# Contiguous stationary operands and two-graph units in the recurrent cell of a graph block

## The diff under test

The tiles that serve as stationary operands (h_hi, h_lo, nmp_hi, nmp_lo, conv_hi, conv_lo) and the PSUM results that they are copied from now keep the order (graph, node), so that each graph's 128 columns are contiguous. Where the convolution needs the order (node, graph), the reordering moves: h_f and a1_f are written by ScalarE from a strided read, and conv_high and conv_low read conv_f with stride. The separate copy h_g now has the order of PSUM, and h_low subtracts from it in place of h_f. In the steady pairs the cell runs as four units of two graphs; the next pair's second aggregate goes ahead of the first unit, and its first aggregate ahead of the third. ScalarE's and VectorE's queues follow: the gates of unit 0 come before those of unit 1, nmp_high and nmp_low of half 1 come first. On GpSimd the first reciprocal roots go ahead of two bias loads, and that of pair 1 ahead of the wait for the gate bias.

```diff
+        def nmp_count(t, k):
+            return 2 * t + (k if t < 2 else 1 - k) + 1
         def nmp_half(t, k):
...
         def by_graph(ap):
...
             return ap.rearrange("p (n b) -> p b n", b=GB)
+        def by_node(ap):
+            return ap.rearrange("p (b n) -> p n b", b=GB)
 
         def blocks(first, last):
...
 
+            norm_rstd(0, 0, slice(0, GB))
+            norm_rstd(1, 0, slice(GB, PB))
             pool.dma_start(bias_row[:, 0:D], b_msg.partition_broadcast(N)).then_inc(bias_in, 16)
             pool.dma_start(bias_row[:, D:D + NSE], b_se.partition_broadcast(N)).then_inc(bias_in, 16)
-            norm_rstd(0, 0, slice(0, GB))
-            norm_rstd(1, 0, slice(GB, PB))
             for i in range(2):
...
                 pool.tensor_tensor(bn_rstd[:, col], bn_rstd[:, col], halves[:, col], ALU.pow).then_inc(bn_rstd_ready, 1)
+            norm_rstd(2, 1, slice(0, PB))
             pool.wait_ge(gate_bias_in, 16 * 4)
...
                                ).then_inc(gate_bias_ready, 1)
-            for t in range(1, NP):
+            for t in range(2, NP):
                 norm_rstd(t + 1, t, slice(0, PB))
...
                 wait(act, msg_done, 3 * s)
+                wait(act, hlo_ready, 2 * (s - 1) + k + 1)
                 for b in range(k * GB, (k + 1) * GB):
...
             def h_copies(t, k):
                 h_columns(t, k)
-                h_by_graph(t, k)
+                h_flat(t, k)
 
             def h_columns(t, k):
...
                 act.wait_ge(hT_done, 2 * t + k + 1)
+                act.activation(h_hi[p][:, half(k)], bank[B_F[k]][:, :], ACT.Relu).then_inc(hhi_ready, 1)
+                act.activation(h_g[k], bank[B_F[k]][:, :], ACT.Relu).then_inc(hg_ready, 1)
+            def h_flat(t, k):
+                act.wait_ge(hT_done, 2 * t + k + 1)
                 wait(act, h_added, 2 * (t - 1))
-                act.activation(h_f[p][:, half(k)], bank[B_F[k]][:, :], ACT.Relu).then_inc(hf_ready, 1)
-                act.activation(h_hi[p][:, half(k)], bank[B_F[k]][:, :], ACT.Relu).then_inc(hhi_ready, 1)
-
-            def h_by_graph(t, k):
-                act.wait_ge(hT_done, 2 * t + k + 1)
-                act.activation(h_g[k].rearrange("p (b n) -> p b n", b=GB), by_graph(bank[B_F[k]]), ACT.Relu
-                               ).then_inc(hg_ready, 1)
+                act.activation(h_f[t % 2][:, half(k)].rearrange("p (n b) -> p n b", b=GB), by_node(bank[B_F[k]][:, :]), ACT.Relu
+                               ).then_inc(hf_ready, 1)
 
             def conv1_out(t, k):
...
                 wait(act, sums_ready, 4 * t)
-                act.activation(a1_f[:, 0:4, k, blocks(0, VN)],
-                               conv1_bank(t, k)[:, :].rearrange("p (r w) -> p r w", r=4), ACT.Relu, bias=bn_shift[:, 0:1], scale=bn_scale[:, 0:1]).then_inc(a1f_ready, 1)
+                act.activation(a1_f[:, 0:4, k, blocks(0, VN)].rearrange("p r (v b) -> p r v b", b=GB),
+                               conv1_bank(t, k)[:, :].rearrange("p (b r v) -> p r v b", b=GB, r=4), ACT.Relu, bias=bn_shift[:, 0:1], scale=bn_scale[:, 0:1]).then_inc(a1f_ready, 1)
 
             def a1_high_sums(t):
...
             def edges(t, k):
                 act.wait_ge(dist_done, 2 * t + k + 1)
-                wait(act, nmp_done, 2 * (t - 1) + k + 1)
+                if t > 0:
+                    act.wait_ge(nmp_done, nmp_count(t - 1, k))
                 act.activation(edge_m[k][:, :], bank[dist_banks(t)[k]][:, :], ACT.Exp).then_inc(edge_ready, 1)
...
             def nmp_high(t, k):
-                act.wait_ge(nmp_done, 2 * t + k + 1)
+                act.wait_ge(nmp_done, nmp_count(t, k))
                 act.activation(nmp_hi[nmp_half(t, k)][:, :], nmp_bank(t, k)[:, :], ACT.Copy).then_inc(nmphi_ready, 1)
...
             def g_scaled(s):
...
             def conv_high(s, k):
                 act.wait_ge(convf_ready, 4 * s + 3 + k)
-                act.activation(conv_hi[:, half(k)], conv_f[:, half(k)], ACT.Relu).then_inc(convhi_ready, 1)
+                act.activation(conv_hi[:, half(k)].rearrange("p (b n) -> p b n", b=GB), by_graph(conv_f[:, half(k)]), ACT.Relu
+                               ).then_inc(convhi_ready, 1)
 
             def gate_seed(s, b):
...
                 conv1_out(0, 0)
-                h_by_graph(0, 0)
+                h_flat(0, 0)
                 conv1_out(0, 1)
-                h_by_graph(0, 1)
+                h_flat(0, 1)
                 weights_high("g")
...
                 h_nodes(0, 0)
+                h_nodes(0, 1)
                 gates_rz(0, 0)
...
                 gate_n(0, 1)
-                h_nodes(0, 1)
                 edges(1, 0)
...
                 a1_high_sums(1)
+                x_normed(2, 0)
                 gates_rz(0, 2)
-                x_normed(2, 0)
+                x_normed(2, 1)
                 gate_n(0, 2)
                 nmp_high(1, 0)
-                x_normed(2, 1)
                 nmp_high(1, 1)
                 gates_rz(0, 3)
-                h_by_graph(2, 0)
-                h_by_graph(2, 1)
+                h_flat(2, 0)
+                h_flat(2, 1)
                 h_columns(2, 0)
...
                 h_nodes(s, 0)
-                h_nodes(s, 1)
+                if s > 1:
+                    h_nodes(s, 1)
                 conv_high(s, 0)
...
                     a1_high_sums(t)
+                    nmp_high(t, 1)
                     a1_high_phases(t)
-                if s + 2 < NP:
-                    x_normed(s + 2, 0)
                 gates_rz(s, 0)
-                gates_rz(s, 1)
+                if s == 1:
+                    h_nodes(s, 1)
                 if ahead:
...
                 gate_n(s, 0)
-                if ahead:
-                    nmp_high(t, 0)
+                gates_rz(s, 1)
+                if s + 2 < NP:
+                    x_normed(s + 2, 0)
                 gate_seed(s, GB + 2)
...
                 if ahead:
-                    nmp_high(t, 1)
+                    nmp_high(t, 0)
                 if s + 2 < NP:
...
             def h_low(t, k):
                 p = t % 2
-                dve.wait_ge(hf_ready, 2 * t + k + 1)
+                dve.wait_ge(hg_ready, 2 * t + k + 1)
                 dve.wait_ge(hhi_ready, 2 * t + k + 1)
-                dve.tensor_tensor(h_lo[p][:, half(k)], h_f[p][:, half(k)], h_hi[p][:, half(k)].bitcast(F32),
+                dve.tensor_tensor(h_lo[p][:, half(k)], h_g[k], h_hi[p][:, half(k)].bitcast(F32),
                                   ALU.subtract).then_inc(hlo_ready, 1)
...
             def phase_sums(t):
...
             def nmp_low(t, k):
-                dve.wait_ge(nmphi_ready, 2 * t + k + 1)
+                dve.wait_ge(nmphi_ready, nmp_count(t, k))
                 i = nmp_half(t, k)
...
             def residual(s, e):
                 dve.wait_ge(t_ready, s + 1)
+                dve.wait_ge(hf_ready, 2 * s + 2)
                 if s == 0:
...
             def conv_low(s, k):
                 dve.wait_ge(convhi_ready, 2 * s + k + 1)
-                dve.scalar_tensor_tensor(conv_lo[:, half(k)], conv_f[:, half(k)], 0.0,
-                                         conv_hi[:, half(k)].bitcast(F32), ALU.max, ALU.subtract
+                low, high = (ap[:, half(k)].rearrange("p (b n) -> p b n", b=GB) for ap in (conv_lo, conv_hi))
+                dve.scalar_tensor_tensor(low, by_graph(conv_f[:, half(k)]), 0.0, high.bitcast(F32), ALU.max, ALU.subtract
                                          ).then_inc(convlo_ready, 1)
...
             def n_hidden(s, u):
...
 
-            def gates(s):
-                n_gate_in(s, 0)
-                n_gate_in(s, 1)
-                z_side(s, 0)
-                z_side(s, 1)
-
             def second_pair():
...
                 parity_part(1, 1)
+                x_stats(3, 0)
+                x_stats(3, 1)
+                x_moments(4, 4 * PB, slice(0, PB))
                 conv_out(1, 1, 0)
...
                 conv_low(1, 1)
-                x_stats(3, 0)
-                x_stats(3, 1)
-                x_moments(4, 4 * PB, slice(0, PB))
                 a1_low_sums(2)
+                nmp_low(2, 1)
+                n_gate_in(1, 0)
                 a1_low_phases(2)
-                gates(1)
+                z_side(1, 0)
+                n_side(1, 0)
+                n_gate_in(1, 1)
+                z_side(1, 1)
                 nmp_low(2, 0)
-                n_side(1, 0)
-                nmp_low(2, 1)
                 n_side(1, 1)
...
                     a1_low_sums(t)
+                    nmp_low(t, 1)
+                n_gate_in(s, 0)
+                if ahead:
                     a1_low_phases(t)
-                gates(s)
+                z_side(s, 0)
+                n_side(s, 0)
+                n_gate_in(s, 1)
+                z_side(s, 1)
                 if ahead:
                     nmp_low(t, 0)
-                n_side(s, 0)
-                if ahead:
-                    nmp_low(t, 1)
                 n_side(s, 1)
...
```

(23 more changed lines are left out.)

## What the kernel has to compute

```python
h = relu(layernorm(x))                       # 64 x 128 nodes x 128
c = relu(bn1(conv1(h)))                      # 1 tap, 128 -> 128 channels
x_conv = relu(bn2(conv2(c)) + h)             # 17 taps along the nodes
s = h @ w_se.T + b_se                        # 3 numbers per node
A = exp(-|s_n - s_m|^2) * adj
x_nmp = A @ relu(h @ w_msg.T + b_msg)        # aggregated messages
gi = concat(x_conv, x_nmp) @ w_ih.T + b_ih   # 3 gates x 128
gh = h @ w_hh.T + b_hh
r, z = sigmoid(gi_r + gh_r), sigmoid(gi_z + gh_z)
out = x + (1 - z) * tanh(gi_n + r * gh_n) + z * h
```

## Where the time went without the edit

| what | value |
|---|---|
| time, median of 3 runs | 350.38 us (349.63 to 350.75) |
| profiled execution, its own time | 349.96 us |
| span of its core | 348.0 us |
| busy: PE / PEld / DVE / ACT / POOL | 321.0 / 312.8 / 271.3 / 225.3 / 25.0 us |
| the same as shares of the span | 92% / 90% / 78% / 65% / 7% |
| weight load for a 17-tap matmul (contiguous), mean | 189 ns |
| weight load for a cell matmul (every fourth element), mean | 326 to 334 ns |
| cell matmuls, nine groups of 64, mean | 399 to 426 ns |
| mean granted TensorE clock | 0.988 of full speed |

### One profiled run, no edit

The page is one execution under the profiler, slowest core; times in us unless marked ns, Lnnn a source line. Parts: engine busy times, 40 slices in busy tenths (PEclk is TensorE's granted clock), DMA queues, the critical chain, the costliest instruction groups (busy, mean ns, idle before and its releaser), DMA issues.

```text
span 348.0 us, 6301 instructions
## 1 busy us (share of the span) xinstructions
PE 321.0 (92%) x2110; PEld 312.8 (90%) x2110; DVE 271.3 (78%) x713; ACT 225.3 (65%) x457; POOL 25.0 (7%) x34
## 2 busy tenths in 40 slices
PE   4987588989896999999999999999999999999993
PEld 4876577979895999999999999999999999999992
DVE  6599997868976688986798598877898688665365
ACT  1666786796585558785679658765879559537131
POOL 6100200200003000200020000200020000000000
PEclk9899999999998999999999999999999999999999
DMA  6990087090094101930075103830094100010001
GB/s 139 260 212 19 1 193 171 32 211 2 0 217 118 31 2 30 211 101 24 0 168 141 57 2 90 173 101 3 2 210 102 36 16 2 1 47 15 2 4 57
DMA packets 28835, 27.87 MB, mean 80 GB/s; under 512 B 2538, under 2 KB 20468, under 8 KB 28676
## 3 DMA queue, kind: packets, MB, share of 16 engines
q1 hardware_dynamic: 27848, 27.01, 33.8%
q0 software_dynamic: 96, 0.07, 0.5%
q10 hardware_dynamic: 860, 0.40, 0.4%
HBM read 23.27 MB, written 4.19 MB: 79 GB/s over the span
## 4 chain that ended last, share of the span: by engine, by line
PE 70%; issue 13%; SPq 4%; ACT 4%; DMA 3%; POOL 2%; DVE 2%; ACTq 0%; POOLq 0%; DVEq 0%
PE banks L1326 12%; PE banks L1327 11%; PE banks L1328 11%; PE banks L1193 9%; PE banks L1194 9%; PE banks L1195 9%; DMA hidden_bias<-in_L_gnn_b_hh 3%; PE banks L1319 3%; PE banks L1276 3%; SPq L298 2%; POOL rstd L373 1%; SPq L305 1%; PE banks L1248 1%; ACT x_norm L435 1%; PE banks L1299 1%
## 5 line engine op out<-in xcount | busy, mean ns | idle before, releaser
L1193 PE MATMUL banks<-a_hi,w_hi 128*128 128x248 f32 (+2 forms) x328 | 93.1, 284 | 6.8 <-DVE w_lo L943 4.2
L1194 PE MATMUL banks<-a_lo,w_hi 128*128 128x248 f32 (+2 forms) x328 | 91.1, 278 | 0.0
L1195 PE MATMUL banks<-a_hi,w_lo 128*128 128x248 f32 (+2 forms) x328 | 91.0, 278 | 0.0
L1193 PEld LDWEIGHTS banks<-a_hi,w_hi 128*128 128x128 f32 x328 | 61.9, 189 | 8.6 <-issue 6.7
L1194 PEld LDWEIGHTS banks<-a_lo,w_hi 128*128 128x128 f32 x328 | 61.9, 189 | 0.5
L1195 PEld LDWEIGHTS banks<-a_hi,w_lo 128*128 128x128 f32 x328 | 61.8, 188 | 0.0
L563 ACT ACTIVATE place<-banks 128x512 f32<-128x512 f32 (+1 forms) x33 | 19.0, 580 | 37.1 <-PE banks L1328 36.4
L890 DVE SCALAR_TENSOR_TENSOR place<-place,banks 128x256 f32<-128x256 f32 (+1 forms) x33 | 13.6, 412 | 31.0 <-ACT place L563 30.8
L558 ACT ACTIVATE banks<-gate_bias 128x512 f32<-128x512 f32 x64 | 35.2, 598 | 0.6 <-DVE place L896 0.5
L373 POOL TENSOR_TENSOR rstd<-var_eps,halves 128x8 f32<-128x8 f32 (+1 forms) x9 | 15.3, 1702 | 213.5 <-DVE var_eps L742 213.5
L1326 PE MATMUL banks<-w_hi,h_hi 128*128 128x384 f32 x64 | 27.3, 426 | 3.4 <-ACT banks L558 3.4
(11 more groups left out here) (154 smaller groups left out, 781.0 us busy)
## 6 DMA issues: line engine op xcount, KB each, us to landing
adj_in<-in_adj SPq DMA_DIRECT2D x64, 256.0 KB, 6.2
place<-in_x SPq DMA_DIRECT2D x32, 64.0 KB, 2.4
out<-x_slot SPq DMA_DIRECT2D x32, 64.0 KB
out<-place SPq DMA_DIRECT2D x30, 64.0 KB
x_slot<-in_x SPq DMA_DIRECT2D x28, 64.0 KB, 2.2
place<-in_L_gnn_conv_w SPq DMA_DIRECT2D x1, 1088.0 KB, 9.0
place<-in_L_gnn_w_ih SPq DMA_DIRECT2D x1, 384.0 KB, 7.8
x_slot<-in_x ACTq DMA_DIRECT2D x4, 64.0 KB, 2.4
```

The costliest lines, as they stand in the source:

```text
L1193: pe.matmul(out, w_hi[:, mat, :], hi, start=start, stop=False)
L1194: pe.matmul(out, w_hi[:, mat, :], lo, start=False, stop=False)
L1195: final = pe.matmul(out, w_lo[:, mat, :], hi, start=False, stop=stop)
```

## On the chip

Faster: a run takes 5.5% less time than it did.

The changed kernel takes 332.14 us (median of 4 runs, 328.47 to 333.14) where the kernel before takes 350.56 us beside it: ratio 0.945, 95% interval 0.937 to 0.953. The profiled execution took 331.48 us, with a span of 329.5 us. Of the four executions the one with the highest mean clock (0.986) was the shortest; the others stood at 0.965 to 0.970, where the profile before had 0.988.

A forecast was written before the change was run, and what follows sets the result against it. TensorE was taken as the bound, its cell limited by strided weight loads. Gains of 11.5 (steady), 2.5 (pair 1), 3.5 (last) and 2 (first) make 19.5, less 0.5 for strides: about 331 us, with shorter waits 329, range 318 to 339.

The forecast's parts named there:

- The mechanism: In the cell, strided weight loads set the pace; contiguous operands save about 0.058 us on each of 576 matmuls, 34 us.
- The steady pairs: Five steady iterations each keep about 2.3 of 4.2 us saved, after waits for conv_lo and seeds: 11.5 us.
- The chain: In the cell, first half of conv_lo ready at about 4.4 us, PE's work done after 3.0: wait about 1.4 us.
- The seeds: Third and fourth units' seeds hang on first and second units' gates, through ScalarE's and VectorE's queues: some 0.5 us more.
- The head: At the kernel's start: 2.5 us gained in pair 1 and 2 in the first, where weights are still being prepared.
- The rival: VectorE and ScalarE pay for the stride, waits at each unit exceed 4.2 us per iteration: about 353 us; slower 0.04.

The follow-up runs named there:

- the layout alone: The kernel before with only contiguous operands and their reads and writes; cell, queue order and GpSimd stay as they were: 340.23 us, ratio 0.968.

## Review

### Why the forecast of the time held, and its distribution over the pairs did not

**The mechanism was right.** The cell's matmuls were held by the load of a stationary operand whose columns lay 16 bytes apart. With contiguous columns their starts went from 0.234 to 0.175 us apart, which is what 384 moving columns take by the measure of the same kernel's 512- and 256-column matmuls (0.23 and 0.12 us); with the new order kept and the stride put back they were 0.23 again. Over 576 matmuls that is 34 us, and where nothing else stood in the way it arrived whole: the cell with its neighbours in pair 6 went from 18.77 to 14.60 us. The Trainium skill (Advanced Engine Details and Errata, section "SBUF Cachelines") states that SBUF has lines of 16 bytes and that a pattern with another line at each access pays a penalty; the traces agree, with the cell's weight loads at 326 to 334 ns strided and 199 to 207 contiguous.

**The steady pairs were the step that failed.** The forecast let each of five pairs keep about 2.3 of 4.2 us, 11.5 in all, with a wait of 1.4 us for the low part of the convolution's result and 0.5 for seeds. Pairs 2 to 5 kept 0.34 us each, pair 6 its 4.2. In pairs 2 to 5 PE stood 2.2 us for conv_lo, and then took 3.7 us for twelve matmuls of the cell that take 2.1 at full clock (1.6 us more): together 3.8 of the 4.2 us. The three parts of it:

- The chain was mis-sized. Its start was where the forecast had it, behind 2.5 us of statistics in VectorE's queue. But the forecast took conv_high and conv_low at their old length and put 0.5 us for all strided accesses of the kernel, while reading conv_f with 16 bytes between elements took ScalarE from 624 to 1116 ns and VectorE from 688 to 1084 ns a half. With that read alone made contiguous, which leaves the values in the wrong order for the cell, the wait fell from 2.2 to 1.4 us, a pair from 37.7 to 35.8, and the kernel took 320.96 us. The reordering had moved a cost from TensorE's load to two engines that stand on the path to TensorE's next wait.
- The statistics made it a wait at all. Moved ahead of an earlier operation, they left no wait for conv_lo in these pairs, and the kernel took 323.5 us; there PE waited 1 us a steady pair in the convolution for VectorE (19.37 us busy of 20.26), and 1.81 us for the masked edges in pair 1.
- The clock was not in the forecast. PE's granted clock was 1.00 until it stood still, then half, in each of pairs 1 to 5. With matmuls of no use put into the standstill it stayed at 1.00, so the standstill brought it down. The Trainium skill (TensorE: Matmul & The Clock Gate, section "Part 1: The HAM clock gate (the "warmup" mystery)") has the array's clock at 1.2 or 2.4 GHz by how busy it has been; the trace agrees with both levels. With filler of 2.0 us in the standstill the cell's stage was 1.46 us shorter and the convolution's 0.57 longer, where PE then had to wait for VectorE: a pair fell from 37.7 to 36.8 us, so a little over half of the loss at half clock was time lost.

**The seeds were over-priced.** The forecast had 0.5 us a pair; PE waits for no seed in the changed kernel, and for none in the run with the statistics moved, where the wait for conv_lo is gone too.

**The head was under-priced.** The forecast gave 4.5 us to pairs 0 and 1; 10.3 us were won there, and this made up for the steady pairs. That the total came out near, with 329 us forecast and 332.14 measured, is luck in this sense: two errors of about 6 us cancelled. Three causes are to be told apart:

- In pair 1 the kernel before waited 3.42 us for the seeds of graphs 4 and 5, and ran at half clock behind it. The new order alone, with strided operands, cut this pair from 45.71 to 41.07 us; contiguous operands with the old order made it 50.06, with a wait of 6.17 us. The forecast's rows were of pairs in which PE was full.
- Between the transposes for pairs 1 and 2 the layout alone took 2.45 us off (34.00 to 31.55), and the whole change 3.6.
- The transposes for pair 1 start at 40.93 and 41.86 us in the two traces with GpSimd's old order, and at 37.7 to 38.8 in the six with the new one. Where two bias loads go out ahead of the first reciprocal roots, the message weights land 5.2 and 5.7 us after their issue, otherwise 2.2 to 3.2. PE waits for these weights at the start, 2.7 and 1.8 us with the old order and at most 0.4 with the new. That part was not run by itself, so the cause is read from traces and not shown by an edit.

**The outcome's main cause**, then: contiguous operands take 34 us of work from TensorE, of which pairs 1 to 5 hand back some 19 us (five times 2.2 us of standstill and 1.6 of half clock) because conv_lo comes later than the faster cell wants it; the new order of queues adds about 4.6 us in pair 1 and, with GpSimd's part, about 3 at the start. That is some 4 us more than the 18.5 us of the span; they went in smaller waits of pairs 0, 1 and 7 (0.91, 1.38 and 0.81 us among them), which were not followed one by one. By edits alone: the new order with GpSimd's part and the strided operands took 4.2 us off the span, although it cost each of pairs 2 to 5 0.9 us, and contiguous operands on top of it took off 14.4.

**The rival,** that engines pay for the stride instead until the kernel is slower, had the right agents: VectorE's and ScalarE's strided reads and the new order's wait took 3.8 of the 4.2 us of a steady pair. What kept it from going over was that the wait occurs once a pair and not at each unit.

### What to carry to other kernels

When a bound engine gets faster by 4 us a pair, price the chain that feeds its next wait from the end of its producer, with the new access patterns in it: a stride taken from one engine's operand turns up in another's read. A pair without the side work (here the last but one, without the statistics) shows in the same trace what the change is worth when nothing is late. And count the head apart: its waits were not those of the steady pairs, and more than half of the gain lay there.

### What the runs showed of the hardware

- The stride cost the reads of SBUF and not those of PSUM: conv_f read with 16 bytes between elements took 1116 in place of 624 ns on ScalarE and 1084 in place of 688 on VectorE, while the same kind of reordering read from PSUM left ScalarE's copies where they were (h_f 608 to 617 ns, the output of the 1-tap convolution 782 to 784).
- Behind standstills of 2.2 us PE's clock fell in each of pairs 1 to 5 of the changed kernel's trace; behind those of 1.4 to 1.5 us in the cell, in the run with the contiguous read of conv_f, it did not. The length of a wait alone does not tell: at the start of pair 1's convolution that same run fell to half clock behind two waits of 0.57 and 1.35 us close together, and the changed kernel, behind 0.54 and 1.38 us at the same place, stayed at 1.00.
- A matmul of plain f32 operands with 128 columns is two instructions and 0.22 us on PE at full clock (18 of them took 3.9 us).
